# First attention: the transposed scores of a pair of heads issued together, on two of three PSUM banks

## The chip, the cores and the metric

One core of a Trainium2 chip runs the whole program. The metric is the device time of one execution in microseconds; the time of a kernel is the median of its runs. The engines are TensorE (PE; its weight loads are listed apart as PEld), VectorE (DVE), ScalarE (ACT), GpSimd (POOL) and SyncE (SP, which here issues the DMAs).

## The reference

Four residual blocks on `x` of shape 2 x 1024 x 256: a causal attention with one shared key and value head, a feed-forward block with 4-bit weights, a windowed attention with rotary positions, and the feed-forward block again. The change is in the first attention, which is

```python
H, D = (NUM_HEADS, HEAD_DIM)          # 16 heads of 16
q = (x @ Wq).reshape(Bsz, Tlen, H, D) # Tlen 1024, two batch entries
k = x @ Wk
v = x @ Wv
scores = jnp.einsum('bihd,bjd->bhij', q, k) / jnp.sqrt(jnp.float32(D))
scores = jnp.where(j <= i, scores, -jnp.inf)
attn = jax.nn.softmax(scores, axis=-1)
out = jnp.einsum('bhij,bjd->bihd', attn, v).reshape(Bsz, Tlen, C)
return out @ Wo + bo
```

## The kernel before

The first attention works in 8 units `u` (two batch entries, each with four groups of four heads). Every engine walks through one list, `PLAN`, and executes those items of it that concern it; `attention_plan` writes the list out before the kernel is built. An item is a letter, a unit and a number:

- M (20 a unit, line 1343 on): the scores in the layout query x key, only for their maxima. TensorE writes them to a pair of banks of 0 to 3, first a causal bf16 matmul (line 1352) where a block is on the diagonal, then one matmul per head (line 1358); VectorE reduces them to negated maxima (line 981). F puts the maxima beside the queries, P and T or R pad and transpose the queries (TensorE line 1338, copied by ScalarE, line 678).
- S (48 a unit): the transposed scores of one head in one of 12 steps, key block x up to 512 queries (line 1372). The widths of the steps of a unit are 512, 384, 256, 128 for the first half of the queries and five times 512, then 384, 256, 128 for the second. The maxima are part of the product already, so that ScalarE takes the exponential straight into `prob` (line 729). Head h of a step uses the array's rows and the operands' partitions 64 (h % 2) to 64 (h % 2) + 63. Score number k (counted from 1 over all units) goes to PSUM bank 4 + k % 3.
- V: the four heads' values of a step (line 1384, bank 7), behind the exponentials of its four scores and, on the diagonal, GpSimd's mask of each pair of heads (line 646). C copies the sum of a half to SBUF (ScalarE), O transposes it (TensorE line 1241, banks 0 to 3) and VectorE divides it (lines 1000, 1001). A and Y are the output projection.

The order comes from a greedy planner (`attention_plan`). It has three streams: `ss` (four S of a step, then V of the step before), `xs` (M, T, R, P, F) and `rest`. `needs` gives an item's predecessors, its estimated time on TensorE in ns and its readers; `begin` gives the earliest time. The loop at line 229 on places the item of the stream that can begin first, and among equals the one whose reader is free first. TensorE works strictly in this order, so that whatever stands behind a waiting item waits as well. An S was estimated at 0.45 w + 10 ns for the first head of a pair and 0.4 of that for the second, and it needed the exponential of the score three before it (`heads[-3]`, line 127). TensorE itself waits for the same: exponential k - 3 ahead of score k (lines 1369 and 1370), which empties the one bank that score k is going to use.

Of the kernel before, what the change touches and what calls it, by code (L numbers as in the profile page):

```python
# [22 lines left out]
ACT = mybir.ActivationFunctionType  # L23
# [50 lines left out]
def chunk_of(step):  # L74
    return 0 if step < CT else 1


def attention_plan():

    SEM, DRAIN = 60, 190

    def act(n):
        return 167 + 0.84 * n

    def dve(n):
        return 155 + 1.045 * n

    def needs(item):
        kind, u, n = item
        b = u // QUADS
        if kind == "G":  # L100
            return [("Y", 0, n)] if u == B else [], 0, [("DVE", 5000)]
        if kind == "L":
            return [("G", u, n), ("N", u - (n == 0), 1 - n)], 0, [("DVE", 1700)]
        if kind == "N":
            return [("L", u, n)], 870, [("ACT", 1200), ("DVE", 1370)]
        if kind == "J":
            return [("N", u, n // 2)], 1560, [("ACT", act(576))]
        if kind == "B":
            return [("J", u, 2 * n + 1)], 0, [("DVE", 1300)]
        if kind == "K":  # L110
            return [("B", u, n)], 440, [("ACT", act(512))]
        if kind == "P":
            return [("J", b, 2 * n + 1), ("R", u - 2, n)], 0, [("POOL", 2200)]
        if kind == "T":
            return [("P", u, n), ("S", u - 2, HEADS // 3 - 1 if n == 0 else HEADS - 1)], 690, [("ACT", act(1024))]
        if kind == "R":
            return [("F", u, n)], 690, [("ACT", act(1024))]
        if kind == "M":
            i, half, p0, np_ = MAXES[n]
            w = max_width(n)  # L120
            d = np_ * max(0.45 * w, 86) + (165 + 80 * np_ if half * C + w == (i + 1) * P else 0)
            return [("T", u, i // CT), ("K", b, half), ("F", u - 1, i // CT)], d, [("DVE", dve(2 * np_ * w))]
        if kind == "F":
            return [("M", u, FIRST_HALF - 1 if n == 0 else len(MAXES) - 1)], 0, [("DVE", 400 + 170 * n)]
        if kind == "S":
            w = step_width(n // 4)
            return ([("R", u, chunk_of(n // 4)), heads[-3] if len(heads) > 2 else None],
                    (0.45 * w + 10) * (1, 0.4)[n % 2], [("ACT", act(w))])
        if kind == "V":
            w = step_width(n)  # L130
            return [("S", u, 4 * n + 3), copies[-1] if n in (0, CT) and copies else None], 1.7 * w + 80, []
        if kind == "C":
            read = None if not copies else outs[-1] if len(outs) == len(copies) else ("O", GROUPS, 0)
            return [("V", u, CT - 1 if n == 0 else STEPS - 1), read], 0, [("ACT", 600)]
        if kind == "O":
            return [("C", u, n)], 440, [("DVE", 690)]
        if kind == "A":
            return [("O", QUADS * u + k, n) for k in range(QUADS)], 870, [("ACT", act(1024)), ("DVE", dve(1024))]
        if kind == "Y":
            return [("A", u, n)], 2710, [("DVE", dve(1024))]  # L140

    def begin(item):
        first, d, readers = needs(item)
        t = free["PE"] if d else 0
        for f in first + ([slots[-2]] if item[0] in X_KINDS and len(slots) > 1 else []):
            if f is None or f[1] < 0:
                continue
            if f not in at:
                return None
            t = max(t, at[f] + SEM)  # L150
        return t

    def place(item):
        kind, u, n = item
        t = begin(item)
        first, d, readers = needs(item)
        if d:
            free["PE"] = t + d
            t += d + DRAIN
        for eng, r in readers:  # L160
            t = free[eng] = max(free[eng], t + SEM) + r
        if kind == "S" and n % 2 == 1 and on_diagonal(n // 4):
            t = free["POOL"] = max(free["POOL"], t + SEM) + 520
        at[item] = t
        if kind in X_KINDS:
            slots.append(item)
        for k, seen in (("S", heads), ("C", copies), ("O", outs)):
            if kind == k:
                seen.append(item)
        plan.append(item)  # L170

    def prologue(b):
        return [("L", b, 0), ("N", b, 0), ("J", b, 0), ("J", b, 1), ("B", b, 0), ("K", b, 0),
                ("L", b, 1), ("N", b, 1), ("J", b, 2), ("J", b, 3), ("B", b, 1), ("K", b, 1)]

    def chunk_order(u):
        return (0, 1) if u < GROUPS - 1 else (1, 0)

    def maxima(u):
        items = []  # L180
        for a in chunk_order(u):
            units = [("M", u, n) for n, m in enumerate(MAXES) if m[0] // CT == a]
            if a == chunk_order(u)[0]:
                units.insert(3, ("T", u, 1 - a))
                if u:
                    units.insert(2, ("R", u - 1, 1))
            else:
                units.insert(2, ("R", u, 1 - a))
                if u + 1 < GROUPS:
                    units.insert(4, ("P", u + 1, 0))  # L190
                    units.insert(6, ("P", u + 1, 1))
                    units.insert(len(units) - 3, ("T", u + 1, chunk_order(u + 1)[0]))
            items += units + [("F", u, a)]
        return items

    def values(u):
        items = []
        for cc in chunk_order(u):
            steps = [n for n in range(STEPS) if chunk_of(n) == cc]
            for n in steps:  # L200
                items += [("S", u, 4 * n + h) for h in range(4)]
                if n > steps[0]:
                    items.append(("V", u, n - 1))
                elif pending:
                    items += [pending.pop(0), pending.pop(0)]
            pending.extend([("V", u, steps[-1]), ("C", u, cc)])
        return items

    free = {"PE": 0.0, "ACT": 0.0, "DVE": 0.0, "POOL": 0.0}
    at, plan = {}, []  # L210
    slots, heads, copies, outs, pending = [], [], [], [], []
    rest = [("G", 0, 0), ("L", 0, 0), ("N", 0, 0), ("G", 0, 1), ("J", 0, 0), ("L", 0, 1), ("J", 0, 1), ("N", 0, 1),
            ("B", 0, 0), ("J", 0, 2), ("K", 0, 0), ("J", 0, 3), ("B", 0, 1), ("K", 0, 1), ("G", 1, 0), ("G", 1, 1)]
    xs, ss = [("P", 0, 0), ("T", 0, 0), ("P", 0, 1)], []
    for u in range(GROUPS):
        xs += maxima(u)
        ss += values(u)
        if u == 0:
            rest += prologue(1)
        for a in chunk_order(u):  # L220
            rest.append(("O", u, a))
            if u % QUADS == QUADS - 1:
                rest += [("A", u // QUADS, a), ("Y", u // QUADS, a)]
        if u == GROUPS - 2:
            rest += [("G", B, 0), ("G", B, 1), ("L", B, 0)]
    xs.append(("R", GROUPS - 1, 0))
    ss += pending
    streams = [ss, xs, rest]
    while any(streams):
        options = []  # L230
        for k, st in enumerate(streams):
            t = begin(st[0]) if st else None
            if t is not None:
                readers = needs(st[0])[2]
                options.append((max(t, free["PE"]), free[readers[0][0]] if readers else 0, k))
        place(streams[min(options)[2]].pop(0))
    return plan


# [47 lines left out]
def build(nc, x, Wq, Wk, Wv, Wo, bo, wq, wk, wv, wo, qw, kw, gW, gS, uW, uS, dW, dS, cos, sin, out):  # L287

    ctx = ExitStack()
    with ctx:  # L290
# [5 lines left out]
        def sem(name):  # L296
            if name not in sems:
                sems[name] = ctx.enter_context(nc.semaphore(name))
            return sems[name]
# [939 lines left out]
        def _(pe):  # L1239
# [4 lines left out]
            for u, (i, nib, j) in enumerate(W_UNITS):  # L1244

                pe.wait_ge(sem("deq"), u + 1)
                for k in (2 * j, 2 * j + 1):
                    n = 2 * u + k - 2 * j
# [11 lines left out]
                for q in range(4 * u, min(4 * u + 4, 20)):  # L1260
                    n = WB_ORDER[q]
# [8 lines left out]
                    for k in range(4):  # L1270
                        if n < 8:
                            r, h = n // 4, (n % 4) * 4 + k
# [4 lines left out]
                        else:  # L1277
                            h, m = (n - 12) * 2 + k // 2, k % 2
# [22 lines left out]
            for kind, u, n in PLAN:  # L1301
# [5 lines left out]
                if kind == "N":  # L1307
                    k = count("N", u, n)
# [34 lines left out]
                elif kind == "M":  # L1343
                    i, half, p0, np_ = MAXES[n]
                    w = max_width(n)
# [17 lines left out]
                elif kind == "S":  # L1363
                    step, h = divmod(n, 4)
                    cc, j = (0, step) if step < CT else (1, step - CT)
                    w0 = C - step_width(step)
                    k = count("S", u, n)
                    pe.wait_ge(sem("q_ready"), count("R", u, cc))
                    if k > 3:
                        pe.wait_ge(sem("exp"), k - 3)  # L1370
                    rows = slice(64 * (h % 2), 64 * (h % 2) + 64)
                    pe.matmul(ps[:, 4 + k % 3, 0:C - w0], kTa[rows, b, j * P:(j + 1) * P],  # L1372
                              qTa[rows, u % 2, h // 2, cc * C + w0:(cc + 1) * C], start=True, stop=True)\
# [164 lines left out]
            with pe.Fori(0, CHUNKS) as c:  # L1538
                for u in range(CT):
                    t = c * CT + u  # L1540
                    m = c * CT + (u + 1)
                    k = t * 4
# [92 lines left out]
```

## Time and profile before

| | us |
|---|---|
| median of 3 runs | 1698.07 (1697.08 to 1700.21) |
| profiled execution | 1697.06 |
| its span | 1695.3 |
| TensorE matmuls busy | 1495.0 (88%) |
| VectorE busy | 1030.8 (61%) |
| ScalarE busy | 783.8 (46%) |
| GpSimd busy | 218.3 (13%) |

The span is read against an engine's busy time: the nearer an engine is to the whole span, the less room there is beside it. Matmuls are pipelined and their listed durations reach from start to modelled end, so the cost of one in a row of them is read from its start to the start of the next. The stage of the first attention takes a little under a fifth of the span; the rest (weights decoded ahead of it, two feed-forward blocks and the second attention behind it) has no item of the list.

### The profile page before, as it was taken

What the parts mean: (1) busy time and instruction counts of PE and PEld (TensorE: products, weight loads), DVE (VectorE), ACT (ScalarE), POOL (GpSimd) and SP (SyncE); (2) the same over time, 40 slices, a digit from 0 to 9 for tenths busy, and PEclk for the clock granted to TensorE, in tenths of its full rate; (3) what the DMA queues carried; (4) which work ended last, traced back from release to release, by engine and by line L of the source; (5) the groups of instructions that cost most, each with busy time, mean ns of one, the idle gap of its engine ahead of it and who ended that gap; (6) DMA issues with size and microseconds to landing.
All of it is one profiled execution on the core that took longest, in us unless ns stands there. A gap on an engine that the chain in (4) does not pass through costs nothing.

```text
span 1695.3 us, 23347 instructions
## 1 busy us (share of the span) xinstructions
PE 1495.0 (88%) x7542; PEld 1083.1 (64%) x7542; DVE 1030.8 (61%) x2068; ACT 783.8 (46%) x1748; POOL 218.3 (13%) x333
## 2 busy tenths in 40 slices
PE   3336999999889999996999899899989998999998
PEld 3234544544468878874776666667667666887887
DVE  7967676676544435447876687677768674333333
ACT  5522577577623333323555455455555553333332
POOL 3312223221200000020111111111111110000000
PEclk9556899999999999997999999999999999999999
DMA  6440000000040000000000000000000004000000
GB/s 226 164 202 1 1 2 1 1 2 1 2 174 1 1 0 0 0 21 8 1 1 1 1 0 0 1 0 0 0 1 0 0 19 180 1 13 13 0 12 12
DMA packets 20355, 45.00 MB, mean 27 GB/s; under 512 B 7600, under 2 KB 17456, under 8 KB 18864
## 3 DMA queue, kind: packets, MB, share of 16 engines
q1 hardware_dynamic: 20272, 44.01, 6.9%
q8 instruction: 38, 0.62, 0.2%
q14 instruction: 45, 0.37, 0.1%
HBM read 28.28 MB, written 15.73 MB: 26 GB/s over the span
## 4 chain that ended last, share of the span: by engine, by line
PE 49%; issue 34%; DVE 7%; POOL 6%; ACT 2%; DMA 2%; POOLq 0%; SPq 0%; DVEq 0%; ACTq 0%
PE ps L1294 11%; PE ps L1296 11%; PE ps L1295 11%; PE ps L1384 4%; POOL prb L667 4%; PE ps L1372 4%; PE ps L1241 3%; PE ps L1358 3%; PE ps L1338 1%; DVE nmax L981 1%; POOL vd L672 1%; PE ps L1352 1%; DVE deq L938 1%; DMA bob<-L_attn_a_bo 1%; DVE val L932 1%
## 5 line engine op out<-in xcount | busy, mean ns | idle before, releaser
L981 DVE TENSOR_REDUCE nmax<-ps 128x2 f32<-128x1024 f32 (+3 forms) x160 | 173.2, 1113 | 83.6 <-PE ps L1358 83.0
L1048 DVE TENSOR_TENSOR prod<-gel,ps 128x512 f32<-128x512 f32 x128 | 88.0, 688 | 215.8 <-PE ps L1296 213.9
L729 ACT ACTIVATE prob<-ps 128x512 f32<-128x512 f32 (+3 forms) x384 | 165.7, 499 | 69.0 <-PE ps L1372 67.6
L678 ACT ACTIVATE inh<-prod 128x512 fp32r<-128x512 f32 x128 | 80.9, 632 | 215.2 <-DVE prod L1048 215.2
L823 ACT ACTIVATE prb<-ps,nmb,rqk 128x128 f32<-128x128 f32 x256 | 113.8, 456 | 118.0 <-DVE nmb L1192 118.0
L756 ACT ACTIVATE gel<-ps 128x512 f32<-128x512 f32 x128 | 76.4, 597 | 151.1 <-PE ps L1296 151.0
L1051 DVE TENSOR_TENSOR inl<-prod,inh 128x512 fp32r<-128x512 f32 x128 | 89.2, 697 | 89.4 <-ACT inh L678 89.4
L1550 PE MATMUL ps<-kTb,qTb 128*128 128x256 f32 x512 | 135.0, 401 | 0.0
L667 POOL TENSOR_TENSOR prb<-prb,rcb 128x512 f32<-128x512 f32 x64 | 66.7, 1043 | 511.6 <-DVE rcb L1197 511.6
L1522 PE MATMUL ps<-wTb,oT 128*128 128x256 f32 x528 | 128.0, 386 | 0.7 <-ACT oT L678 0.7
L1550 PEld LDWEIGHTS ps<-kTb,qTb 128*128 128x128 f32 x512 | 93.7, 196 | 29.3 <-ACT prb L823 8.4
L1086 DVE TENSOR_REDUCE ssb<-sqb 128x4 f32<-128x512 f32 x85 | 57.9, 683 | 84.8 <-ACT sqb L789 84.0
L1372 PE MATMUL ps<-qTa,kTa 64*128 64x512 f32 (+3 forms) x384 | 99.2, 388 | 8.9 <-ACT prob L729 7.2
L1522 PEld LDWEIGHTS ps<-wTb,oT 128*128 128x128 f32 x528 | 97.8, 196 | 12.5 <-ACT oT L678 1.5
L1294 PE MATMUL ps<-xTh,wgl 128*128 128x512 f32 x256 | 102.7, 401 | 3.3 <-DVE xTl L1024 3.3
L1296 PE MATMUL ps<-xTh,wuh 128*128 128x512 f32 x256 | 101.4, 396 | 0.0
L1295 PE MATMUL ps<-xTl,wuh 128*128 128x512 f32 x256 | 101.4, 396 | 0.0
L1294 PE MATMUL ps<-xTh,wul 128*128 128x512 f32 x256 | 101.1, 395 | 0.0
L1296 PE MATMUL ps<-xTh,wgh 128*128 128x512 f32 x256 | 101.0, 395 | 0.0
L1296 PE MATMUL ps<-inh,wdh 128*128 128x512 f32 x256 | 100.8, 394 | 0.0
L1295 PE MATMUL ps<-xTl,wgh 128*128 128x512 f32 x256 | 100.7, 393 | 0.0
L1294 PE MATMUL ps<-inh,wdl 128*128 128x512 f32 x256 | 100.6, 393 | 0.0
(208 smaller groups left out, 3153.9 us busy)
## 6 DMA issues: line engine op xcount, KB each, us to landing
wb_keep<-wTs SPq DMA_DIRECT2D x1, 5120.0 KB, 18.0
wTb<-wb_keep SPq DMA_DIRECT2D x1, 5120.0 KB, 18.9
wdl<-wd_keep SPq DMA_DIRECT2D x8, 512.0 KB, 5.2
wqr<-L_attn_b_wq SPq DMA_DIRECT2D x1, 2048.0 KB, 11.3
wor<-L_attn_b_wo SPq DMA_DIRECT2D x1, 2048.0 KB, 14.6
X<-L_attn_a_x SPq DMA_DIRECT2D x1, 2048.0 KB, 10.2
wd_keep<-wdl SPq DMA_DIRECT2D x1, 2048.0 KB, 6.3
wd_keep<-wdh SPq DMA_DIRECT2D x1, 2048.0 KB, 10.8
```

Of the source, the lines that this page charges most:

```text
L667: pool.tensor_tensor(v, v, rcb[:, g % 2, :].rearrange("p (h d) -> p h d", d=1).broadcast_to([P, 4, P]), ALU.mult).then_inc(sem("p_final"), 1)
L729: act.activation(prob[:, (v - 1) % 2, h, 0:w], ps[:, 4 + k % 3, 0:w], ACT.Exp).then_inc(sem("exp"), 1)
L823: act.activation(prb[:, g % 2, h, :], keys(u % 2)[:, h, :], ACT.Exp, bias=nmb[:, g % 2, h:h + 1], scale=rqk[:, u % 2, 4 * g + h:4 * g + h ...
L981: dve.tensor_reduce(nmax[:, u % 2, i, half, 2 * p0:2 * (p0 + np_)].rearrange("p (k b) -> p b k", b=2), ps[:, bank:bank + 2, 0:np_ * w].rea ...
L1048: dve.tensor_tensor(prod[:, st % 2, :], gel[:, st % 2, :], ps[:, 4 + st % 2, :], ALU.mult)\
L1051: dve.tensor_tensor(inl[:, st % 3, :], prod[:, st % 2, :], inh[:, st % 3, :].bitcast(F32), ALU.subtract)\
L1294: pe.matmul(o, ll, rh, start=start, stop=False)
L1295: pe.matmul(o, lh, rl, start=False, stop=False)
L1296: return pe.matmul(o, lh, rh, start=False, stop=stop)
L1372: pe.matmul(ps[:, 4 + k % 3, 0:C - w0], kTa[rows, b, j * P:(j + 1) * P], qTa[rows, u % 2, h // 2, cc * C + w0:(cc + 1) * C], start=True, s ...
L1522: last = pe.matmul(ps[:, 7, 0:E], oT[:, h, :], woT[:, h, :], start=h == 0, stop=h == HB - 1, skip_group_check=True)
L1550: last = pe.matmul(o, qTb[:, 4 * g + h, :], kTb[:, :, g, :], start=True, stop=True)
```

## The change

S items are now handled two at a time, the heads 2p and 2p + 1 of a step:

- The planner asks for the exponential of the score two before (`heads[-2]`) ahead of the first head of a pair and for none ahead of the second. It estimates the second at 0.1 of the first. When it places the first head of a pair, it places the second at once behind it, so that nothing comes between.
- TensorE waits for exponential k - 2 ahead of the first score of a pair, which empties the two banks that the pair uses, and not at all ahead of the second.

The operations themselves, their sizes, banks and semaphore increments are as before. ScalarE, VectorE and GpSimd follow the new list.

```diff
@@ -124,8 +124,8 @@
         if kind == "S":
             w = step_width(n // 4)
-            return ([("R", u, chunk_of(n // 4)), heads[-3] if len(heads) > 2 else None],
-                    (0.45 * w + 10) * (1, 0.4)[n % 2], [("ACT", act(w))])
+            return ([("R", u, chunk_of(n // 4)), heads[-2] if n % 2 == 0 and len(heads) > 2 else None],
+                    (0.45 * w + 10) * (1, 0.1)[n % 2], [("ACT", act(w))])
@@ -233,7 +233,10 @@
-        place(streams[min(options)[2]].pop(0))
+        st = streams[min(options)[2]]
+        place(st.pop(0))
+        if plan[-1][0] == "S":
+            place(st.pop(0))
     return plan
@@ -1366,8 +1369,8 @@
                     k = count("S", u, n)
                     pe.wait_ge(sem("q_ready"), count("R", u, cc))
-                    if k > 3:
-                        pe.wait_ge(sem("exp"), k - 3)
+                    if h % 2 == 0 and k > 2:
+                        pe.wait_ge(sem("exp"), k - 2)
```

## Rows read from the trace of the kernel before

**Rows 1.** The page, part 1: busy us, share of the span, instructions.

```profile
PE 1495.0 (88%) x7542; PEld 1083.1 (64%) x7542; DVE 1030.8 (61%) x2068; ACT 783.8 (46%) x1748; POOL 218.3 (13%) x333
```

**Rows 2.** The tile prob, whole span: durations min/median/max; idle and waiting in us, times.

```profile
L729 ACT ACTIVATE prob<-ps x384: 270/574/692, 157.2 to 464.6; 128x512 f32<-128x512 f32 x96, 128x384 f32<-128x384 f32 x32, 128x256 f32<-128x256 f32 x32, 128x128 f32<-128x128 f32 x32
...
  PE ps L1372: 67.6, 94
...
  PE ps L1372: 7.2, 20
```

**Rows 3.** Busy time by stretch of the attention stage; the first line names the columns.

```profile
core 0: us, PE busy (x) PEld busy (x) DVE busy (x) ACT busy (x) POOL busy (x), PEclk, DMA share, GB/s
...
250.00:284.00 34.00, 32.68 (x257) 15.98 (x256) 23.48 (x30) 24.76 (x55) 9.74 (x24) 1.00 0.01 1
...
352.00:386.00 34.00, 32.49 (x258) 15.94 (x258) 23.98 (x30) 24.97 (x54) 9.74 (x24) 1.00 0.01 2
386.00:420.00 34.00, 31.85 (x240) 14.77 (x238) 24.65 (x26) 23.84 (x54) 6.53 (x16) 1.00 0.00 1
420.00:466.00 46.00, 41.20 (x300) 19.95 (x300) 25.49 (x73) 30.09 (x70) 9.87 (x24) 1.00 0.01 1
```

**Rows 4.** Timeline of VectorE: start us, us, engine, line, operation, count, idle before.

```profile
249.77 3.48 DVE L981 TENSOR_REDUCE nmax<-ps 128x2 f32<-128x1024 f32 x3 [1.23 <-PE ps L1358]
...
283.89 1.22 DVE L981 TENSOR_REDUCE nmax<-ps 128x2 f32<-128x1024 f32 x1 [1.23 <-PE ps L1358]
```

**Rows 5.** The chain's shares by line, from 250 to 284 and 386 to 420.

```profile
by line: PE ps L1384 27.6%; PE ps L1372 21.5%; PE ps L1358 16.3%; DVE nmax L981 14.2%; PE ps L1338 9.6%; PE ps L1352 6.2%; PE ps L1241 3.9%; ACT prob L729 3.2%; issue 1.4%
...
by line: PE ps L1384 25.5%; PE ps L1372 21.1%; PE ps L1358 17.8%; ACT prob L729 13.6%; ACT qTa L678 8.5%; PE ps L1352 5.0%; DVE nmax L981 3.6%; issue 2.5%; PE ps L1338 2.5%; PE ps L1241 1.7%
```

**Rows 6.** Timeline of TensorE's matmuls, from 259 to 269.

```profile
259.06 0.50 PE L1372 MATMUL ps<-qTa,kTa 64*128 64x512 f32 x1
259.49 0.89 PE L1338 MATMUL ps<-identr,qpad_odd 128*128 128x128 f32 x8
...
265.66 0.50 PE L1358 MATMUL ps<-kTa,qTa 64*128 64x512 f32 x2
266.00 0.40 PE L1372 MATMUL ps<-qTa,kTa 64*128 64x512 f32 x2
266.24 0.39 PE L1358 MATMUL ps<-kTa,qTa 64*128 64x512 f32 x2
266.46 0.39 PE L1372 MATMUL ps<-qTa,kTa 64*128 64x512 f32 x1
267.17 0.46 PE L1372 MATMUL ps<-qTa,kTa 64*128 64x512 f32 x1 [0.32 <-ACT prob L729]
267.56 1.07 PE L1384 MATMUL ps<-prob,vpad 128*32 128x512 f32 x8
268.56 0.50 PE L1372 MATMUL ps<-qTa,kTa 64*128 64x512 f32 x2
268.99 0.88 PE L1338 MATMUL ps<-identr,qpad_odd 128*128 128x128 f32 x8
```

**Rows 7.** The same timeline, from 249.5 to 252.2.

```profile
249.56 0.34 PE L1372 MATMUL ps<-qTa,kTa 64*128 64x384 f32 x1
249.83 0.28 PE L1352 MATMUL ps<-causal,identb 128*128 128x128 bf16 x2
...
251.05 0.29 PE L1352 MATMUL ps<-causal,identb 128*128 128x128 bf16 x2 [0.27 <-DVE nmax L981]
...
252.18 0.66 PE L1241 MATMUL ps<-ident,OT 128*128 128x128 f32 x4 [0.25 <-DVE nmax L981]
```

**Rows 8.** The chain in order of time: start us, us, what.

```profile
249.77 2.37 DVE nmax L981 x2
```

**Rows 9.** Timeline of both engines, from 442.8 to 445.6.

```profile
442.85 0.73 PE L1372 MATMUL ps<-qTa,kTa 64*128 64x512 f32 x3
...
443.38 2.06 ACT L729 ACTIVATE prob<-ps 128x512 f32<-128x512 f32 x4 [0.60 <-PE ps L1372]
...
444.12 0.47 PE L1372 MATMUL ps<-qTa,kTa 64*128 64x512 f32 x1 [0.54 <-ACT prob L729]
...
444.52 1.06 PE L1384 MATMUL ps<-prob,vpad 128*32 128x512 f32 x8
...
445.52 0.61 PE L1372 MATMUL ps<-qTa,kTa 64*128 64x384 f32 x3
```

**Rows 10.** Timeline of ScalarE, from 270 to 274.

```profile
270.06 1.03 ACT L678 ACTIVATE qTa<-ps 128x1024 fp32r<-128x1024 f32 x1
270.97 3.33 ACT L729 ACTIVATE prob<-ps 128x512 f32<-128x512 f32 x6
```

## The prediction

> **What bounds the kernel now.** I read the busy table first [rows 1]: TensorE's matmuls are busy 88% of the span and no other engine passes 61%. So the question is whether the edited stage is a TensorE stage too, and whether a busy TensorE there is a streaming one. The exponentials of the scores (ScalarE, line 729) run from 157.2 to 464.6 us [rows 2]; that is the only stretch the edit can touch, some 309 us. Cut at the boundaries of the repeating work [rows 3], it shows TensorE at 92 to 96% of each 34 us piece at a granted clock of 1.00 (the 2.4 GHz level), ScalarE at 70 to 73% in the full pieces, VectorE at 69 to 73%. The repeat itself is read from VectorE's first reduction behind its pause at 249.77 and the same one at 283.89 [rows 4]: one unit (four heads of one batch entry) costs 34.1 us.
>
> The chain of waits of the piece from 250 to 284 [rows 5] gives lines 1384, 1372, 1358, 1338, 1352 and 1241 of TensorE 27.6 + 21.5 + 16.3 + 9.6 + 6.2 + 3.9 = 85.1%, VectorE's maxima 14.2% and the exponentials 3.2%. In the piece from 386 to 420 [rows 5] the exponentials and the copy of queries have 13.6 + 8.5 = 22.1%. So the stage is set by the order and the passes of TensorE, with a part set by VectorE (a bank that a maximum has not left) and a late part set by ScalarE.
>
> **What a score costs.** The two heads of a pair use different halves of the array's rows, and started one behind the other they share one pass. At 266.00 two 512-wide scores are issued and the maximum's matmul behind them starts at 266.24: 0.24 us for both [rows 6]. That matmul and its partner, as wide and paired in the same way, take 0.22 us until the score at 266.46 [rows 6]; a lone 512-wide score has as many columns to pass and can hardly cost less. Ahead of work on the whole array the figures are higher, and again the same for one as for two: a lone score at 259.06 has the transposes behind it at 259.49, a pair at 268.56 has them at 268.99, 0.43 us each [rows 6]. The result that carries the forecast: a score that is issued away from its partner costs a whole further pass, 0.22 to 0.43 us.
>
> The Trainium skill, page TensorEngine Tiling (Array Packing), section Tiling Modes, says that independent tiles can load and multiply in parallel and that a change of tiling mode drains the engine; by that, merging also removes some changes of mode. The 0.24 against 0.43 us above agrees with it, and 0.43 would be the price for each removed pass.
>
> **Part 1, the order (lines 127 and 236).** In the order that the planner of the kernel before writes out there are 192 pairs: 144 stand together, 5 have only an F between (no TensorE work), and 43 have TensorE work between: 16 a maximum M, 10 an O, 8 a T and an M, the other 9 more than that or an M with a P. The change joins all 43. It removes at most 43 passes: 43 x 0.22 = 9.5 us at the low price, 43 x 0.43 = 18.5 us at the high one. I take 0.27 us, the lone 384-wide score at 249.56 whose follower starts at 249.83 [rows 7], since most of the 43 have a maximum as a neighbour: 11.6 us.
>
> Not all of that is on the path. In a middle unit there are five such places. Two of them (around the maximum at 249.83 and the transposes at 252.18) lie where TensorE waits for VectorE's maxima: idle 0.27 us ahead of 251.05 and 0.25 us ahead of 252.18 [rows 7], the chain going through 2.37 us of VectorE [rows 8]. A pass saved there becomes waiting. Three of five stay: 11.6 x 0.6 = 7.0 us.
>
> The pair also leaves space. In the step at 266 the third head's score went at 266.46 and the fourth's waited for an exponential until 267.17 [rows 6]; joined, both go at 267.17, the values behind them still at about 267.6, and 0.22 us of the hole are free for a maximum that otherwise stands behind the values. TensorE waited 20 times in all for an exponential ahead of a score [rows 2]; half of them used gives 20 x 0.22 x 0.5 = 2.2 us. The planner's own changed cost (a second score at 0.1 in place of 0.4 of the first) moves other items as well. The trace cannot price that; I bound it by one M step on or off each of the eight units' paths, 0.34 us from 265.66 to 266.00 [rows 6], twice over: 8 x 2 x 0.34 = 5.4 us to either side, and take zero.
>
> **Part 2, the wait (lines 1369 to 1370).** Banks rotate by three. Before, score k waits for exponential k-3; now the first of a pair waits for k-2, which frees both its banks, and the second waits for nothing. The second's gate was already that same exponential, so it is not later. Only the first of a pair moves, by up to one exponential. In the undisturbed loop at the end of the stage [rows 9]: exponentials start at 443.38, the fourth score is let go at 444.12, the values go at 444.52 and the next scores at 445.52. That is 0.74 + 0.40 + 1.00, plus 0.53 from the scores at 442.85 to the exponential: 2.67 us, and TensorE sits inside this loop at the gate that does not move. For the first of the second pair the account is: released at 444.12 in place of about 443.3, so its exponential cannot start before 444.12 + 0.53 = 444.65, while the second head's ends its slot at 443.38 + 2 x 0.52 = 444.42 (four took 2.06 us). ScalarE idles 0.23 us. The third head's exponential then lets the next pair go at about 445.4, still ahead of the values' end at 445.52: covered by 0.1 us, and nothing is paid. Behind the waiting pair on TensorE stand the values of the step before and whatever the plan put there; they stood behind the fourth score's same wait already.
>
> Where ScalarE has no slack, the bubble is paid. It idled ahead of 94 exponentials for a score [rows 2]; 192 pairs minus 94 leaves 98 places where it now runs through, for instance with six exponentials without a break at 270.97 [rows 10]. 98 x 0.23 = 22.5 us more idle time, of which the exponentials' share of the chain counts: between 3.2% and 13.6% [rows 5], I take 7%: 1.6 us. A pair ahead of the values costs 0.43 where the lone fourth score cost 0.40: 0.03 us in at most 96 steps, 2.9 us, and I take 40 of them, 1.2 us.
>
> The instructions, loads and DMAs are as many as before, no DMA queue is passed, and GpSimd's mask only needs the same exponentials; with 9.87 us busy in 46 us [rows 3] a shift of 0.2 us is hidden there. The other stages hold the same code.
>
> **Sum.** -7.0 - 2.2 + 1.6 + 1.2 = -6.4 us. The profiled execution took 1697.06 us (span 1695.3 and 1.8 around it), 1.0 below the median of 1698.07. From the profiled one 1690.7, from the median 1691.7: I say 1691.5. A measurement tells about 0.2%, 3.4 us, from no change.
>
> **The rivals.**
> *The saved passes turn into waits (no change).* If all five places of a unit behave as the two do that wait for VectorE, nothing is left but 2.2 of space against 2.8 of cost: 1698. For it: VectorE's 14.2% of the chain, and its reductions of 1.2 us need the same two banks. Against it: it is busy 69% only. Chance 0.23.
>
> *ScalarE becomes the bound (slower).* Two free banks in place of one mean that one score, not two, stands ready while a pair is fetched; fetching takes 0.19 + 0.53 us (release and score) against the 0.52 us of one exponential. The bubble of 0.23 us comes on the path wherever ScalarE's copies (32 of queries, 1.03 us each [rows 10], and 16 of outputs) keep it from catching up. With two thirds of the 98 places on the path it costs 65 x 0.23 = 15.0 us, against 7.0 + 2.2 - 1.2 = 8.0 us that are left of the gain: 1698.07 + 7.0 = 1705; it turns the sign once the bubbles on the path pass 8.0 / 0.23 = 35. For it: the 22.1% in the late piece. Against: ScalarE rests 27% of a unit. Chance 0.19, with an unlucky order of the maxima counted here. The same page of the Trainium skill, in its section on performance considerations, warns that tiling speeds up TensorE but not the emptying of PSUM, which may become the bottleneck; that rule would have this rival win.
>
> *The order comes out much better (faster still).* All 43 passes at 0.43 us are on the path and the waits' space is filled: 18.5 + 2.2 - 2.8 = 17.9 us, 1680. For it: 85% of the chain is TensorE. Chance 0.08.
>
> *It doesn't do what it says.* If the planner's pairs stood together but were still released apart, nothing would move; one wait per pair in the code excludes that, so it has no chance of its own.
>
> **How the numbers follow.** Forecast 0.50, with its own bounds: low price and order's spread on one side, high price on the other, 1685 to 1696. The range must take in the no-change case and some of the slower one, and little of the best one: 1682 to 1704. Faster by over 0.2% (below 1694.7): most of the forecast's 0.50, 0.45, and 0.08: 0.53. Within 0.2%: 0.23 and the 0.05 left of the forecast, less a little of it that spills to the slower side: 0.26. Slower: 0.21.
>
> **What would show it.** In the profile after: the plan's lone scores gone, so that line 1372 appears in groups of two; the unit's period near 34.1 - 6.4 / 8 = 33.3 us; the last exponential of the stage some 6 us earlier than 464.6; ScalarE idling for scores at more than 94 places but by about 0.2 us each; VectorE's maxima with more than 14% of a unit's chain if the first rival is at work. I am wrong if the period does not shorten, if ScalarE's share of the chain passes TensorE's loss, or if the stages behind 466 us change at all.

## The result, and the profile after

| | before | after |
|---|---|---|
| median | 1697.71 us | 1728.62 us |
| ratio, 95% interval | | 1.0184 (1.0159 to 1.021) |
| span of the profiled execution | 1695.3 us | 1726.0 us |
| exponentials of the stage, first to last | 157.2 to 464.6 | 157.5 to 491.7 |

The change makes the kernel 31 us slower; the forecast was 6.4 us faster. The ratio of an experiment is to runs of before beside it on the same chip. Those had medians of 1703 to 1705 us and single runs from 1697 to 1708, so that differences of 0.2 to 0.3% between experiments on different chips are near the noise; the runs of before beside the change were at the low end. Of the 30.7 us in the span, 27.1 are there by the start of the last exponential; the rest comes just behind, where the stage ends. The page of after, part 1, and then the tile `prob` over the whole span (they answer to [rows 1, 2]):

```profile
PE 1507.1 (87%) x7542; PEld 1083.8 (63%) x7542; DVE 1032.2 (60%) x2068; ACT 788.7 (46%) x1748; POOL 217.8 (13%) x333
```

```profile
L732 ACT ACTIVATE prob<-ps x384: 271/568/668, 157.5 to 491.7; 128x512 f32<-128x512 f32 x96, 128x384 f32<-128x384 f32 x32, 128x256 f32<-128x256 f32 x32, 128x128 f32<-128x128 f32 x32
...
  PE ps L1375: 76.4, 156
...
  PE ps L1375: 24.2, 46
```

The same 384 exponentials with the same median. ScalarE waits for a score 156 times, not 94, yet only 8.8 us longer in all (its long idling ahead of copies, 10.37 and 3.71 us in the rows below, is not in that figure); TensorE waits for an exponential ahead of a score for 24.2 us, not 7.2. The stretches of the stage (columns as in [rows 3]) show where the time is:

```profile
268.00:302.00 34.00, 31.43 (x256) 14.87 (x254) 24.97 (x30) 24.69 (x54) 9.29 (x23) 1.00 0.00 1
302.00:336.00 34.00, 31.13 (x250) 14.61 (x242) 23.19 (x29) 24.05 (x53) 9.29 (x23) 1.00 0.01 1
336.00:370.00 34.00, 29.99 (x179) 16.63 (x178) 24.81 (x29) 11.22 (x23) 5.61 (x14) 0.72 0.01 1
370.00:404.00 34.00, 29.32 (x214) 14.44 (x216) 10.54 (x14) 21.58 (x47) 6.18 (x16) 0.93 0.00 1
```

The two pieces up to 336 have nearly the busy times of before. From 336 to 370 ScalarE is busy a third of the time and VectorE 73%, and TensorE's granted clock is 0.72; behind that VectorE is busy 31%. The same shows in where the units begin: the first exponential of unit 4 starts at 331.6 us where before had 317.3, that of unit 5 at 393.2 where before had 361.7. Over half of the loss comes between these two. Finer, TensorE's matmuls and then ScalarE in the timeline of after:

```profile
349.78 0.39 PE L1355 MATMUL ps<-causal,identb 128*128 128x256 bf16 x2 [0.27 <-DVE nmax L984]
350.10 2.02 PE L1361 MATMUL ps<-kTa,qTa 64*128 64x128 f32 x8
352.66 0.61 PE L1355 MATMUL ps<-causal,identb 128*128 128x256 bf16 x2 [0.54 <-DVE nmax L984]
...
355.32 0.80 PE L1361 MATMUL ps<-kTa,qTa 64*128 64x512 f32 x2 [0.73 <-DVE nmax L984]
...
364.47 1.12 PE L1244 MATMUL ps<-ident,OT 128*128 128x128 f32 x4 [0.27 <-DVE nmax L984]
...
366.63 0.73 PE L1375 MATMUL ps<-qTa,kTa 64*128 64x512 f32 x2
...
370.47 1.93 PE L1387 MATMUL ps<-prob,vpad 128*32 128x512 f32 x8
```

```profile
348.79 0.59 ACT L732 ACTIVATE prob<-ps 128x512 f32<-128x512 f32 x1
349.55 1.02 ACT L681 ACTIVATE qTa<-ps 128x1024 fp32r<-128x1024 f32 x1 [0.17 <-PE ps L1341]
360.95 1.02 ACT L681 ACTIVATE qTa<-ps 128x1024 fp32r<-128x1024 f32 x1 [10.37 <-PE ps L1341]
365.68 0.60 ACT L681 ACTIVATE OT<-ps 128x512 f32<-128x512 f32 x1 [3.71 <-PE ps L1244]
367.40 1.09 ACT L732 ACTIVATE prob<-ps 128x512 f32<-128x512 f32 x2 [1.12 <-PE ps L1375]
```

For 18 us (349.38 to 367.40) no exponential starts. TensorE issues the maxima 8 to 19 of unit 5 with only transposes of queries between them, held by VectorE. Its clock is at the lower level for most of it:

```profile
350.00:355.00 5.00, 3.96 (x18) 1.71 (x16) 4.01 (x4) 0.57 (x1) 0.00 (x0) 0.57 0.00 0
355.00:360.00 5.00, 3.89 (x15) 1.76 (x15) 4.82 (x6) 0.00 (x0) 0.00 (x0) 0.50 0.02 3
360.00:365.00 5.00, 4.34 (x21) 2.38 (x20) 3.77 (x4) 1.02 (x1) 0.00 (x0) 0.50 0.00 0
```

The list of items that the planner writes says why the scores stop. The score stream stands at copy C4.0, which in the planner needs the O of unit 3's second half to be placed first. That O and a maximum both need the same bank pair and both have VectorE as reader, so they tie on time and on reader, and the tie goes to the stream with the lower number, the maxima. The O gets no turn until the maxima stop at their own predecessors: `M5.8 ... M5.16 T6.0 M5.17 M5.18 M5.19 O3.1`. The planner had let the maxima get ahead before that: ahead of the first score of unit 5, 23 maxima of units 5 and 6 are placed, against 17 of unit 5 in the order of before. The maxima taken early are missing later, when scores and values run alone in the loop of [rows 9]:

```profile
384.39 1.08 ACT L732 ACTIVATE prob<-ps 128x512 f32<-128x512 f32 x2 [0.37 <-PE ps L1375]
385.64 1.08 ACT L732 ACTIVATE prob<-ps 128x512 f32<-128x512 f32 x2 [0.16 <-PE ps L1375]
387.04 0.87 ACT L732 ACTIVATE prob<-ps 128x384 f32<-128x384 f32 x2 [0.31 <-PE ps L1375]
```

TensorE in the same step:

```profile
383.86 0.51 PE L1375 MATMUL ps<-qTa,kTa 64*128 64x512 f32 x2
385.14 0.50 PE L1375 MATMUL ps<-qTa,kTa 64*128 64x512 f32 x2 [0.77 <-ACT prob L732]
...
386.56 0.44 PE L1375 MATMUL ps<-qTa,kTa 64*128 64x384 f32 x2
```

### The profile page after: what moved, and what is told of

Its sections match the earlier page's. It is cut to its first block, busy times and chain, and to the rows that moved or that the text cites. A ratio compares the mean times of both kernels' runs of the same rounds, so it can differ in the third digit from the quotient of the medians.

```text
span 1726.0 us, 23157 instructions
## 1 busy us (share of the span) xinstructions
PE 1507.1 (87%) x7542; PEld 1083.8 (63%) x7542; DVE 1032.2 (60%) x2068; ACT 788.7 (46%) x1748; POOL 217.8 (13%) x333
## 4 chain that ended last, share of the span: by engine, by line
PE 48%; issue 33%; DVE 8%; POOL 6%; ACT 3%; DMA 2%; POOLq 0%; SPq 0%; DVEq 0%; ACTq 0%
PE ps L1297 11%; PE ps L1299 11%; PE ps L1298 11%; PE ps L1387 4%; POOL prb L670 4%; PE ps L1375 4%; PE ps L1361 3%; PE ps L1244 2%; DVE nmax L984 2%; ACT prob L732 2%; PE ps L1341 1%; POOL vd L675 1%; PE ps L1355 1%; DVE deq L941 1%; DVE val L935 1%
## 5 line engine op out<-in xcount | busy, mean ns | idle before, releaser
L1375 PE MATMUL ps<-qTa,kTa 64*128 64x512 f32 (+3 forms) x384 | 82.3, 420 | 24.6 <-ACT prob L732 24.2
```

## The experiments

**The change taken apart.** Three kernels: the new wait in the old order, the old waits in the new order, and the new kernel with such ties decided for the O; then the old waits with that planner.

```diff
# wait_only, on before
-                    if k > 3:
-                        pe.wait_ge(sem("exp"), k - 3)
+                    if h % 2 == 0 and k > 2:
+                        pe.wait_ge(sem("exp"), k - 2)
# order_only: the same lines the other way round, on after
# after_fair, on after; fair_old is after_fair with the old waits
+                stuck = st[0][0] == "O" and ss and begin(ss[0]) is None
-                options.append((max(t, free["PE"]), free[readers[0][0]] if readers else 0, k))
+                options.append((max(t, free["PE"]), -1 if stuck else free[readers[0][0]] if readers else 0, k))
```

> The order of before, with the new wait alone: exponential k-2 ahead of the first score of a pair, none ahead of the second. Theory (the order is the cause): within 3 us of before, 1695 to 1701, as ScalarE's bubble of 0.23 us falls mostly where it has slack. Rival (two free banks starve ScalarE): 1710 or more, with more than 94 exponentials that ScalarE idles ahead of on the path and the unit's period well over 34.1 us.

Measured 1.0257 (1.0212 to 1.0302). That is the rival's number and more than the whole change costs; the mechanism turns out another than the rival's (below).

> The new order with the waits of before (exponential k-3 ahead of every score). Theory (the order is the cause): 1722 to 1732, near the changed kernel's 1728.6, with the run of twelve maxima without a score between and the granted clock of about 0.5 in it still there. Rival (the wait): close to before, 1698 to 1705.

Measured 1.0134 (1.0101 to 1.0167), 1725.85 us; the last exponential at 490.8 and the clock down again between 340 and 400. The theory's number.

> The changed kernel, but where the score stream cannot go on (it stands behind a copy C that needs an O), the planner puts that O ahead of a maximum that could begin at the same time. This breaks up the run of twelve maxima and changes nothing else in the planner. Theory (that run, from 350 to 375 us, and the lower clock in it, cost most): 1704 to 1714, no granted clock near 0.5 between 300 and 450 us. Rival (the order is worse everywhere, the run is only where it shows): still 1722 or more.

Measured 1.0036 (1.0019 to 1.0053). The clock is 1.00 from 300 to 450 us. Deciding these ties takes back 0.0148 by the ratios, some 25 of the 31 us, and 21 us by the medians (1728.62 and 1707.43 on different chips). The new rule works on every such tie, the first at O0.0, and 349 of the 775 places of the list differ, so it is not a test of the one run alone. But the first exponential of unit 4 is at 327.3 and that of unit 5 at 371.1, against 331.6 and 393.2 in the changed kernel: 4 us of the gain lie ahead of unit 4 and 18 in the unit that had the run.

> The changed planner with the O ahead of the maxima where the scores are stuck, and the old waits (k-3 ahead of each score). If the wait costs 0.5% in any order, as the changed kernel against the new order with old waits showed, this is 1697 to 1703. If the new wait costs only where something stands between the scores of a pair, it is the same as with the new wait, 0.2 to 0.5% over before.

Measured 1.0012 (0.9999 to 1.0025), between the two cases. These four kernels form a square: the run of maxima costs 1.5% with the new wait and 1.2% with the old; the wait costs 0.5% with the run and 0.24% without, both with intervals that overlap, and 0.2 and 0.1% by the medians in us; what is left of the order is 0.1%, which is not clear of nothing. In the new order, where no pair is split, the wait is nearly harmless. In the old order it costs 2.6%: something that only split pairs have.

**What the wait holds.** The new wait on the 149 pairs without TensorE work between their scores, and on the 43 others.

```diff
# wait_together; wait_split has "not together(u, n)"
+                    if together(u, n):
+                        if h % 2 == 0 and k > 2:
+                            pe.wait_ge(sem("exp"), k - 2)
+                    elif k > 3:
+                        pe.wait_ge(sem("exp"), k - 3)
```

> The order of before. The new wait (k-2 ahead of the first, none ahead of the second) only for the 149 pairs that have no TensorE work between their scores; the 43 split pairs keep the old waits. Theory A (the new wait costs by what it holds that stands between the scores of a pair): 0 to 0.5% over before, and no time at the lower clock from 200 to 440 us. Rival C (the wait costs in itself): 1.5% or more.

Measured 1.0041 (1.0024 to 1.0058).

> The complement: the new wait only for the 43 split pairs, the old waits for the 149 others. Theory A: 1.8 to 2.8% over before, nearly all that the wait on every pair cost. Rival C: under 1%, by the share of pairs 43/192 of 2.6%, that is 0.6%.

Measured 1.0255 (1.0211 to 1.0298): a fifth of the waits costs as much as all of them. The profile of wait_only shows how, in the step that stands at 215.3 in before; first wait_only, then before, matmuls and ScalarE:

```profile
217.07 0.34 PE L1372 MATMUL ps<-qTa,kTa 64*128 64x384 f32 x2
...
217.76 0.59 ACT L678 ACTIVATE OT<-ps 128x512 f32<-128x512 f32 x1
218.24 0.88 ACT L729 ACTIVATE prob<-ps 128x384 f32<-128x384 f32 x2
218.88 0.41 PE L1372 MATMUL ps<-qTa,kTa 64*128 64x384 f32 x1 [1.47 <-ACT prob L729]
219.22 0.28 PE L1352 MATMUL ps<-causal,identb 128*128 128x128 bf16 x2
...
221.24 1.93 PE L1384 MATMUL ps<-prob,vpad 128*32 128x512 f32 x8
```

```profile
215.32 0.51 PE L1372 MATMUL ps<-qTa,kTa 64*128 64x384 f32 x3
...
216.01 0.59 ACT L678 ACTIVATE OT<-ps 128x512 f32<-128x512 f32 x1
216.17 0.29 PE L1352 MATMUL ps<-causal,identb 128*128 128x128 bf16 x2 [0.35 <-ACT qTa L678]
...
217.65 1.07 PE L1384 MATMUL ps<-prob,vpad 128*32 128x512 f32 x8
```

In before, the third score goes with the first two at 215.32, and two maxima fill the time until the fourth. With the new wait the third score stands until 218.88 behind an exponential that ScalarE reaches only after its two copies, and the maxima, which need only the first of those copies, stand behind it: 1.47 us idle in place of 0.35. A microsecond behind that idling the granted clock is 0.50 (1.00 up to 219.9, 0.50 from 220.0 to 223.2); the values take 1.93 us, not 1.07. So the waiting and the lower clock come together, and wait_only and wait_split don't part them.

**What joining gains.** Five kernels keep the old order but join the split pairs.

```diff
# join_up, on before (join_up_first, join_up_second: only the first or second pair of a step)
+def joined(plan):
+    out = []
+    for item in plan:
+        if item[0] == "S" and item[2] % 2:
+            continue
+        out.append(item)
+        if item[0] == "S":
+            out.append((item[0], item[1], item[2] + 1))
+    return out
-PLAN = attention_plan()
+PLAN = joined(attention_plan())
# join_down: the first score moves down to its partner; join_down_wait: that with the new wait
```

> The order of before, in which only the second score of each split pair is pulled up to stand right behind the first; waits as before (k-3 for each). It tests the term of the prediction by itself: 43 passes saved. By the prediction's terms 1688 to 1694. Rival (a saved pass turns into waiting, or the pulled-up score's wait holds what stood between): 1697 or more.

Measured 1.0146 (1.0115 to 1.0178): the term by itself has the wrong sign.

> The order of before with the second score pulled up only in the first pair of a step (18 pairs with TensorE work between). Theory D (what stands between the third and fourth head's scores fills the wait for the exponential of the first head, so that pulling up hurts in the second pair of a step): within 0.4% of before. Rival (pulling up hurts anywhere): 0.6% or more.

Measured 1.0067 (1.0039 to 1.0096), above what the theory allowed and in the rival's range.

> The order of before with the second score pulled up only in the second pair of a step (25 pairs). Theory D: 1.0 to 1.6% over before, nearly all that pulling up everywhere cost (1.46%). Rival: 0.8%, the share of 25 in 43.

Measured 1.0138 (1.0099 to 1.0177). That is within the theory's range, but with the run before it the theory does not stand as it was: the 25 second pairs cost 0.055% each and the 18 first ones 0.037%, and the intervals allow the same for both. Pulling up costs at both places. The step of join_up_second that answers to 212.24 in before:

```profile
216.29 0.63 PE L1386 MATMUL ps<-qTa,kTa 64*128 64x512 f32 x2
216.49 2.06 ACT L743 ACTIVATE prob<-ps 128x512 f32<-128x512 f32 x4 [0.56 <-PE ps L1386]
217.23 0.46 PE L1386 MATMUL ps<-qTa,kTa 64*128 64x512 f32 x1 [0.30 <-ACT prob L743]
217.62 0.66 PE L1255 MATMUL ps<-ident,OT 128*128 128x128 f32 x4
218.21 0.43 PE L1398 MATMUL ps<-prob,vpad 128*32 128x128 f32 x8
```

The transposes of O wait behind the fourth score; in before they started 0.56 us behind the group that holds the third one, and filled that time:

```profile
212.24 0.63 PE L1372 MATMUL ps<-qTa,kTa 64*128 64x512 f32 x2
212.44 2.09 ACT L729 ACTIVATE prob<-ps 128x512 f32<-128x512 f32 x4 [0.56 <-PE ps L1372]
212.80 0.66 PE L1241 MATMUL ps<-ident,OT 128*128 128x128 f32 x4
213.39 0.50 PE L1372 MATMUL ps<-qTa,kTa 64*128 64x512 f32 x1
213.82 0.42 PE L1384 MATMUL ps<-prob,vpad 128*32 128x128 f32 x8
```

From that group to the values it is 1.92 us in join_up_second (216.29 to 218.21) and 1.58 us in before (212.24 to 213.82).

> The order of before, but here the first score of a split pair is pushed down to stand right ahead of the second, so that what stood between the two stands ahead of both; waits as before. The same 43 passes are saved as with the second score pulled up, which cost 1.5%. Theory A (what stood between the two filled the time in which TensorE waits for an exponential, and pulling the second score up put it behind that wait): 1692 to 1702, the filler keeps its place, no or hardly any time at the lower clock in the attention stage. Rival B (any joining starves ScalarE, which then holds TensorE): 1715 or more.

Measured 1.0039 (1.0021 to 1.0057), 1709.48 us, above the range of theory A and far below rival B. With the filler ahead of both scores, 1.1% of the 1.5% is gone. But 43 passes fewer still bring nothing, and the clock was not free of the lower level (0.74 from 340 to 360 us).

> As the kernel with the first score pushed down, with the new wait (exponential k-2 ahead of the first, none ahead of the second). In this order nothing stands between the scores of a pair, so the new wait delays only the first score. Theory A (the new wait cost 2.6% in the order of before because it also held what stood between the scores of split pairs): within 5 us of the same order with the old waits. Rival C (the wait itself costs, the first score no longer runs in the hole and TensorE waits longer at a stretch, the clock falls): 15 us or more over it.

Measured 1.0061 (1.0042 to 1.008): 0.2% (4.6 us) over the same order with the old waits, as between after_fair and fair_old.

**What a pass costs, and the clock.** One score of each step is computed twice.

```diff
# before_twice, on before; wait_twice the same on wait_only
+                    if h == 2 and k > 3:
+                        pe.wait_ge(sem("exp"), k - 3)
+                        score()
```

> Control. The kernel before, with the third head's score of each step computed twice, 95 further matmuls straight behind the wait for exponential k-3. A pass of its own costs 0.22 to 0.43 us where TensorE is the bound: 95 x 0.22 to 95 x 0.43 = 21 to 41 us at most; where it falls into a hole, nothing. I expect +10 to +30 us, no lower clock.

Measured 1.004 (1.0021 to 1.0059), less than expected: 0.40% for 95 passes more is 6.8 us, 0.07 us each, and 0.04 to 0.11 by the interval. The added pass runs behind the third head's wait and ahead of the fourth's, and TensorE waits for an exponential ahead of a score 8 times, not 20, so part of it fills waits. It is the price at that place and not at the places of the 43.

> The order of before with the new wait, and the third head's score of each step computed twice: once behind the wait for exponential k-3, in the hole that the new wait leaves, and again behind the new wait. Theory (a good half of the 40 us that the new wait cost is the lower clock that its longer holes bring): although there is more work in it, it is no slower than the same kernel without the second computing, and within 20 us of its control (the kernel before with the same doubling), with the granted clock back at 0.97 or more from 200 to 470 us. Rival (the cost is the waiting itself, the clock is a side effect): 40 us over its control.

Measured 1.0198 (1.0157 to 1.0239). With the additional work it is no slower than wait_only, but its intervals touch and its clock did not stay up: 0.52 to 0.67 in the tens of microseconds from 220 to 250. It also stayed 1.6% over its control before_twice. It doesn't separate waiting from clock.

```diff
# after_dense, on after: the maxima's matmuls of unit 5, 9 to 19
+                    for again in range(2 if u == 5 and n > 8 else 1):
```

> The changed kernel, with the eleven maxima 9 to 19 of unit 5 computed twice by TensorE (same operands, same banks, same waits), so that it works where it waits for VectorE in the run of maxima. Theory (the lower clock in that run and behind it is a good part of its cost): the granted clock from 350 to 375 us stays near 1 and the time falls by 4 to 12 us under the changed kernel, with more work in it. Rival (the clock is a side effect, the run costs because the scores stand still): the same time or up to 8 us more, by the doubled passes.

Measured 1.0214 (1.0194 to 1.0234), against 1.0184 (1.0159 to 1.021): no gain, which is the rival's number. The clock did stay up there (columns as in [rows 3]), until behind 385:

```profile
355.00:360.00 5.00, 3.74 (x26) 1.79 (x24) 4.57 (x5) 0.00 (x0) 0.00 (x0) 1.00 0.00 0
...
390.00:395.00 5.00, 4.54 (x32) 2.32 (x24) 0.00 (x0) 1.98 (x6) 1.22 (x3) 0.50 0.00 0
```

From the two 128-wide exponentials ahead of the run to the copy of A behind it, first after, then after_dense:

```profile
345.82 0.45 ACT L732 ACTIVATE prob<-ps 128x128 f32<-128x128 f32 x2 [2.74 <-PE ps L1375]
...
367.40 1.09 ACT L732 ACTIVATE prob<-ps 128x512 f32<-128x512 f32 x2 [1.12 <-PE ps L1375]
...
375.06 1.02 ACT L681 ACTIVATE xTh<-ps 128x1024 fp32r<-128x1024 f32 x1 [3.20 <-PE ps L1244]
```

```profile
346.30 0.45 ACT L732 ACTIVATE prob<-ps 128x128 f32<-128x128 f32 x2 [2.84 <-PE ps L1376]
...
348.78 1.09 ACT L732 ACTIVATE prob<-ps 128x512 f32<-128x512 f32 x2 [0.16 <-PE ps L1376]
...
367.77 1.09 ACT L732 ACTIVATE prob<-ps 128x512 f32<-128x512 f32 x2 [1.03 <-PE ps L1376]
...
372.52 1.02 ACT L681 ACTIVATE xTh<-ps 128x1024 fp32r<-128x1024 f32 x1 [1.16 <-PE ps L1244]
```

The whole is 29.24 against 26.22 us, 3.0 us less, but not inside the run. The stretch in which no exponential starts is as long at either level: 18.0 us (349.38 to 367.40) against 17.9 (349.87 to 367.77), as VectorE holds it. The gain lies behind it, where scores, values and transposes follow: 7.66 us (367.40 to 375.06) against 4.75. It was lost again: in after_dense the clock fell to 0.50 from 385 to 400, in the stretch where scores run alone, and its last exponential comes at 495.0. So the lower clock costs about 3 us here, and the standing still of the scores does not come from it.

How much the clock can be in the others is bounded by an estimate. A stretch at half clock could be shorter by half of itself at most, so no more than (1 - clock) x length can be won. From the start of the first exponential to the end of the last one:

| kernel | us | mean granted clock | (1 - clock) x us | over before: us, of it clock at most |
|---|---|---|---|---|
| before | 307.6 | 0.97 | 9.2 | |
| after_fair | 314.4 | 0.95 | 15.7 | 6.8, 6.5 |
| after | 334.5 | 0.92 | 26.8 | 26.9, 17.6 |
| wait_only | 343.6 | 0.91 | 30.9 | 36.0, 21.7 |
| wait_split | 351.3 | 0.88 | 42.2 | 43.7, 33.0 |
| gate3_old | 361.2 | 0.87 | 47.0 | 53.6, 37.8 |

The clock has two digits, which leaves each bound open by 2 to 3 us. In these six the stage is the longer the lower its clock; join_down (316.5 us at 0.96) and before_twice (313.0 at 0.98) are some us longer than their clock would have it. Which of the two follows from the other is not shown by that, and the run of maxima shows how loose the bound can be: some 8 us by it for the 17 us at the lower level in which no exponential starts, and 0.1 us measured.

**Two further orders.**

> Pairs are placed together by the planner, but its estimate keeps the old gate (the exponential of the score three before) and TensorE the old waits. The planner then doesn't hold the scores back, and maxima run ahead less. Theory (the planner's new gate lets the maxima run ahead of the scores, 23 in place of 17 at unit 5): 1692 to 1703, no run of twelve maxima. Rival (any order with joined pairs is slow): 1710 or more.

```diff
# gate3_old, on after, with the old waits on TensorE
-            return ([("R", u, chunk_of(n // 4)), heads[-2] if n % 2 == 0 and len(heads) > 2 else None],
+            return ([("R", u, chunk_of(n // 4)), heads[-3] if len(heads) > 2 else None],
```

Measured 1.0368 (1.0316 to 1.042), the slowest of all and a plain miss: there is no run of twelve maxima in it (nine at most, at the start), and the clock is below 0.9 in much of the stage. Its cause stays open. So joining pairs in the planner is not safe by itself, even without the tie.

> The kernel before with one part of the change alone: the planner's estimate of a second score at 0.1 in place of 0.4 of the first; heads placed one by one, old gate, old waits. It shows how far the time moves by a reordering without any of the mechanisms (55 split pairs in place of 48). Expected within 8 us of before, either way.

```diff
# before_cost, on before
-                    (0.45 * w + 10) * (1, 0.4)[n % 2], [("ACT", act(w))])
+                    (0.45 * w + 10) * (1, 0.1)[n % 2], [("ACT", act(w))])
```

Measured 1.0043 (1.0028 to 1.0058), 7 us more from one coefficient of an estimate.

## Why the prediction was wrong

- **The size of the gain failed first.** "43 x 0.27 = 11.6 us", 7.0 of it on the path. The 0.24 us of a pair and the 0.22 to 0.43 of a lone score are right as durations, but not as a price: where a score is split from its partner, it mostly runs in time that is free. An added pass at a good place costs 0.07 us (before_twice), and joining the 43 gains nothing: it costs 0.4% (join_down) or 1.5% (join_up). I read TensorE's 85% of the chain as work without slack, while a step cannot pass its gate before the exponential that the gate waits for, and what stands ahead of the gate uses time that passes anyway. (The shares listed in [rows 5] add up to 104%, so that the 85% is too high as well.)
- **What stands between the scores was taken for a cost of splitting.** Much of it was filler for that wait: put behind the fourth score it costs 1.5%, put ahead of both 0.4%. The rows at 267.17 [rows 6] show a hole with nothing to fill it; the rows at 212.80 show a split pair that fills it.
- **"They stood behind the fourth score's same wait already"** is the step that failed for the wait. It holds for what stands behind the pair. What stands between the two scores of a pair did not wait for the second one's exponential before, and wait_split against wait_together shows that nearly all of the 2.6% in the old order comes from those pairs; the lower clock that follows the waits is a part of it (33.0 of 43.7 us at most). In the changed kernel no pair is split, and the wait costs 0.24 to 0.5%; there the account held in kind: the loop takes 2.70 us (383.86 to 386.56 on TensorE) for the 2.67 and 0.03 forecast, and the bubble of the third exponential is 0.16 us where 0.23 was worked out. Over the stage ScalarE waited for a score at 62 more places, not 98, and 8.8 us longer, not 22.5.
- **The bound of the new order failed by size.** "8 x 2 x 0.34 = 5.4 us to either side, and take zero", against 21 to 25 us for one rule of the planner on ties. This is the term that gave the result its sign and most of its size. I bounded a reordering by single items, though the trace shows no limit of that sort, and the rule of the tie was to be read in the loop of the planner.
- **The rivals.** The first, that the saved passes turn into waits, was right about the gain: no kernel that joined the pairs got faster. The slower one named ScalarE as the bound, at 1705. ScalarE did wait at more places (156 for 94, and 99 in order_only), but that is the part of 0.5% or less. An unlucky order was only "counted here" and not worked out; it was the main case. The Trainium skill, page TensorEngine Tiling (Array Packing), section Performance Considerations, says that tiling speeds up TensorE but not the emptying of PSUM, and that the copy out of PSUM may become the bottleneck after a fourfold speed-up. The trace agrees with the sign but not with the rival's mechanism: in the slow stretch ScalarE started no exponential for 18 us, and it was VectorE's emptying of the maxima's banks that held TensorE, because the order had put twelve maxima there.
- **TensorE's clock** was taken as fixed at 1.00. It fell to 0.50 in the run of maxima, where that cost 3.0 us, nearly all behind the run, and in wait_only behind a wait of 1.47 us.

Not settled: how the rest of the 21 to 25 us divides between the standing still in the run and the lack of maxima behind it; how much of the 2.6% of the new wait in the old order is the clock; and why gate3_old is that slow.

## What to carry to other kernels

In an in-order queue a wait is priced by what stands behind it and what could have stood ahead: before merging two issues, look at what lies between them and whether that fills a wait, and price a saved instruction by a kernel that adds one more of it at the same place. When a change touches a list scheduler, read the list it writes (longest run without the critical stream, lead of one stream over another) before any account of single instructions; a rule for ties in it was worth 21 to 25 us here.

## What was not expected of the hardware

TensorE's granted clock went from 1.00 to 0.50 inside a stage in which it is busy 86 to 92% of each 34 us piece shown. In wait_only it did so behind idling of 1.47 us (at 218.88). In after much less stood ahead of it: the clock is 1.00 up to 350.7 and 0.50 from 350.8 on, behind idling of 0.38 us (at 347.79) and 0.27 us (at 349.78); the waits of 0.54 and 0.73 us come when it has fallen. It is back at 1.00 from 374.7 on. At the lower level a step's values took 1.93 us in place of 1.07. Doubling the matmuls in that run kept the clock at 1.00, left the run itself as long (17.9 against 18.0 us) and shortened what follows it by 2.9 us.
